# Two PSUM tiles instead of four in the projections, a different place for the last squares, and another split of the output stores

**Profile.** One profiled execution on the slowest core, in us unless ns is written; L12 is line 12 of the kernel. 1 busy time (PEld: TensorE's weight loads), 2 busy tenths in 40 slices (PEclk: granted clock), 3 DMA queues, 4 the chain that ended last, 5 costly groups with the idle time before them and its releaser, 6 DMA issues.

```text
span 2590.0 us, 25006 instructions; the slowest of 8 cores (2586.1 to 2590.0 us)
## 1 busy us (share of the span) xinstructions
PE 2198.3 (85%) x9522; PEld 952.7 (37%) x9712; DVE 951.2 (37%) x1052; ACT 417.0 (16%) x412; POOL 358.2 (14%) x245
## 2 busy tenths in 40 slices
PE   0468749999999999999925865899999999999993
PEld 0123204444444444444402321344444444444440
DVE  2366552222323222332374855322222322222224
ACT  0113121111111111111301212111111111111121
POOL 1111000202112020220010200020202202021100
PEclk9779769999999999999957976899999999999995
DMA  8316102554363644536049502236445264544601
GB/s 151 47 21 98 25 8 41 77 78 70 61 98 54 98 76 66 83 47 106 2 62 213 97 9 33 33 59 98 72 66 87 43 98 73 91 66 65 98 1 65
DMA packets 84115, 177.20 MB, mean 68 GB/s; under 512 B 1824, under 2 KB 2976, under 8 KB 84000
## 3 DMA queue, kind: packets, MB, share of 16 engines
q0 software_dynamic: 79632, 158.61, 40.7%
q1 hardware_dynamic: 4368, 16.99, 2.1%
HBM read 325.81 MB, written 8.39 MB: 129 GB/s over the span
## 4 chain that ended last, share of the span: by engine, by line
PE 80%; DVE 9%; DMA 5%; issue 3%; ACT 2%; DVEq 0%; POOL 0%; ACTq 0%; POOLq 0%; SPq 0%
PE U L289 79%; DMA KV<-xT 4%; DVE B L379 1%; DMA out<-A 1%; DVE X L490 1%; ACT TR L600 1%; DVE X L486 1%; DVE A L648 1%; DVE A L644 1%; PE U L508 1%; DVE D L374 1%; ACT BR L319 1%; DVE B L604 0%; DVE B L463 0%; DVE DK L374 0%
## 5 line engine op out<-in xcount | busy, mean ns | idle before, releaser
L289 PE MATMUL U<-B,W 128*128 128x512 bf16 x6897 | 1548.7, 384 | 221.6 <-DVE B L379 119.8
L289 PEld LDWEIGHTS U<-B,W 128*128 128x128 bf16 x7040 | 690.5, 98 | 1081.0 <-issue 270.1
L618 DVE TENSOR_TENSOR X<-U,X 128x1024 f32<-128x1024 f32 x256 | 313.4, 1224 | 558.8 <-PE U L289 558.8
L600 ACT ACTIVATE TR<-U 128x1024 bf16<-128x1024 f32 x256 | 261.9, 1023 | 1527.3 <-PE U L289 1527.3
L289 PE MATMUL U<-BR,W 128*128 128x512 bf16 x2257 | 499.0, 379 | 5.2 <-DVE B L444 1.4
L289 PEld LDWEIGHTS U<-BR,W 128*128 128x128 bf16 x2304 | 222.8, 98 | 279.9 <-issue 15.1
L570 POOL TENSOR_TENSOR B<-Y1B,WBt 128x1024 bf16<-128x1024 bf16 x112 | 233.7, 2116 | 413.3 <-PE U L289 413.3
L604 DVE TENSOR_TENSOR B<-TR 128x1024 bf16<-128x1024 bf16 x128 | 88.6, 692 | 366.0 <-ACT TR L600 366.0
L604 DVE TENSOR_TENSOR BR<-TR 128x1024 bf16<-128x1024 bf16 x128 | 88.6, 692 | 362.7 <-ACT TR L600 362.7
L281 POOL DMA_DIRECT2D W<-wuT x32 | 28.0, 875 | 640.2 <-PE U L289 640.2
L281 POOL DMA_DIRECT2D W<-wdT x32 | 28.9, 902 | 633.4 <-PE U L289 610.4
(11 more groups left out here) (79 smaller groups left out, 575.3 us busy)
## 6 DMA issues: line engine op xcount, KB each, us to landing
W<-wuT POOLq DMA_DIRECT2D x32, 2048.0 KB, 18.9
W<-wdT POOLq DMA_DIRECT2D x32, 2048.0 KB, 17.0
X<-xT SPq DMA_DIRECT2D x4, 2048.0 KB, 24.2
out<-A SPq DMA_DIRECT2D x4, 2048.0 KB, 11.1
KV<-xT POOLq DMA_DIRECT2D x24, 256.2 KB, 3.8
W<-wkT POOLq DMA_DIRECT2D x2, 2048.0 KB, 24.9
W<-wvT POOLq DMA_DIRECT2D x2, 2048.0 KB, 39.9
W<-wrT POOLq DMA_DIRECT2D x2, 2048.0 KB, 33.7
```

Source lines behind the costliest of these rows:

```text
L289: T.matmul(U[u][0:m_, n * 512:n * 512 + r.shape[-1]], l, r, start=st_, stop=sp))
L600: lambda p_=pr, t2=tr: S.activation(t2[:, :], U[p_][:, 0:HALF], AF.Relu))
L618: lambda c2=cc, p_=pr: V.tensor_tensor(Xv[:, c2, 0:HALF], U[p_][:, 0:HALF], Xv[:, c2, 0:HALF], ALU.add))
```

**Timings so far.**

| what | value |
|---|---|
| timed runs, median of 2 | 2929.46 us (2915.45 to 2943.47) |
| the profiled execution's own time | 2591.85 us |
| its span on the slowest core | 2590.0 us |
| TensorE matmul busy | 2198.3 us (85%) |
| VectorE busy | 951.2 us (37%) |
| ScalarE busy | 417.0 us (16%) |
| GpSimd busy | 358.2 us (14%) |
| mean granted TensorE clock, all cores | 0.924 to 0.926 |

**Computes.**

```python
# attention-like part, scan over time
xk = x * time_mix_k + xx * (1 - time_mix_k)      # xx is x shifted by one token; xv, xr alike
k, v, r = proj(xk, Wk), proj(xv, Wv), proj(xr, Wr)
state = kv_t + exp(time_decay) * state           # kv = k * v
o = r_t * (time_first * kv_t + state)
x = _layernorm(x + (layernorm(out) * ln_g + ln_b) @ Wo.T)
# 8 experts, top 2
h = square(relu((x * w_t) @ wu.T)); acc = acc + h @ wd.T
x = _layernorm(x + acc)
```

**Modification.** The K projection always uses U0 and the V projection U1; before, odd chunks used U2 and U3. The R and the Wo projection alternate between two tiles instead of four. In the last MoE phase the square of each chunk is issued right behind its copy, into B2 instead of BR. In `tail` the store of the second half is split in two, and the stores no longer register as readers of A2 while `tail` writes; their readings are put on A2 after it.

```diff
@@ attn_phase
-                uk = 0 if mc % 2 == 0 else 2
-                uv = 1 if mc % 2 == 0 else 3
-                proj_mms(slots["wk"], B1v, bB1c, mc, pair=uk, w=w)
-                proj_mms(slots["wv"], B2v, bB2c, mc, pair=uv, w=w)
+                proj_mms(slots["wk"], B1v, bB1c, mc, pair=0, w=w)
+                proj_mms(slots["wv"], B2v, bB2c, mc, pair=1, w=w)
...
             for mc in range(KC):
-                pr = mc % 4
+                pr = mc % 2
                 proj_mms(slots["wr"], BRv, bBRc, mc, pair=pr)
...
             for mc in range(KC):
-                pr = mc % 4
+                pr = mc % 2
                 proj_mms(s_wo, B1v, bB1c, mc, pair=pr)
@@ moe_phase
+            final = next_pro is None
...
+                        if final:
+                            ln_sq(Y1B, bY1c, B2, bB2c, cc, dve=False)
...
-            for mc in range(KC):
-                ln_sq(Y1B, bY1c, BR, bBRc, mc, dve=False)
+            if not final:
+                for mc in range(KC):
+                    ln_sq(Y1B, bY1c, BR, bBRc, mc, dve=False)
...
-            ln_reduce(Y1B, bY1c, BR, bBRc)
+            if final:
+                ln_reduce(Y1B, bY1c, B2, bB2c)
+            else:
+                ln_reduce(Y1B, bY1c, BR, bBRc)
@@ tail
+                gs = []
+
+                def odma(c0, c1):
+                    g = Buf("A2g")
+                    g.w = bA2.w
+                    go = Buf("OUTg")
+                    P.op("sync", [go], [g],
+                         lambda h=half_idx, a=c0, b=c1: SY.dma_start(
+                             out_r[:, a:b, h * HALF:(h + 1) * HALF],
+                             A2v[:, a:b, :]), dma=True)
+                    gs.append(g)
...
                     if mc == 3:
-                        P.op("sync", [bOUT], [bA2],
-                             lambda h=half_idx: SY.dma_start(
-                                 out_r[:, 0:4, h * HALF:(h + 1) * HALF],
-                                 A2v[:, 0:4, :]), dma=True)
-                P.op("sync", [bOUT], [bA2],
-                     lambda h=half_idx: SY.dma_start(
-                         out_r[:, 4:8, h * HALF:(h + 1) * HALF],
-                         A2v[:, 4:8, :]), dma=True)
+                        odma(0, 4)
+                    elif mc == 5:
+                        odma(4, 6)
+                odma(6, 8)
+                for g in gs:
+                    for s, v in g.r.items():
+                        if bA2.r.get(s, 0) < v:
+                            bA2.r[s] = v
```

More of the change, by code:

```diff
@@ L406, in attn_phase @@
                 kvt, bkv = KVS[mc % 2], bKV[mc % 2]
-                uk = 0 if mc % 2 == 0 else 2
-                uv = 1 if mc % 2 == 0 else 3
-                proj_mms(slots["wk"], B1v, bB1c, mc, pair=uk, w=w)
-                proj_mms(slots["wv"], B2v, bB2c, mc, pair=uv, w=w)
+                proj_mms(slots["wk"], B1v, bB1c, mc, pair=0, w=w)
+                proj_mms(slots["wv"], B2v, bB2c, mc, pair=1, w=w)
                 tr, btr = TRS[mc % 2], bTR[mc % 2]
[L412 to L417, removed]
+                P.op("scalar", [bdk], [bU[0]],
+                     lambda d=dk, w2=w: S.activation(d[:, 0:w2], U[0][:, 0:w2],
+                                                     AF.Copy))
+                P.op("scalar", [btr], [bU[1]],
+                     lambda t2=tr, w2=w: S.activation(t2[:, 0:w2], U[1][:, 0:w2],
+                                                      AF.Copy))
                 P.op("gpsimd", [bkv], [btr, bdk],
```

**Predicted.** TensorE was taken to bind in the projections, VectorE and output transfers at the turn of the halves, a serial chain at the end. Plus 2, minus 2 and minus 16 gave about minus 16 us: 2912 us, range 2880 to 2942.

**Outcome.** About level: a run takes 0.39% less time than it did.

| | median, us | runs |
|---|---|---|
| before | 2593.32 | 12 |
| changed | 2582.96 | 13 |

The ratio is 0.9961, with a 95% interval of 0.9951 to 0.9971: 7.5 to 12.7 us faster, about 10 of 2593. That is within 2%. In some executions one die (four cores of the chip) or both show a lower granted clock and take some per cent longer, the two timed runs of before shown ahead (2915.45 and 2943.47 us) among them; the ratio leaves such executions out. The profiled execution took 2583.93 us.

What follows compares the result with a forecast made beforehand.

Steps and rivals of the forecast that it cites:

- The level: Whole kernel: timed runs 13% above the profiled one, about the same saving expected there, giving 2912 us.
- together minus 16: Kernel end: seven squares under the matmuls minus 6.7, the tail's 6.99 us store wait gone, smaller last store minus 2.3.
- Plus 2 us in each half: R stage, two tiles: third group wants U0 after 6.9 us, VectorE's first copy ends at 8.9, so TensorE waits.
- That is 3.9 back, less the 2 above: Second half's R stage: earlier scans bring its 34.4 us back to 30.5, less the two-tile wait of 2 us.
- Plus 1.5 (estimate): Turn of the halves: the earlier stores compete with the load of Wv, costing 1.5 us.
- Minus 1.6: Turn of the halves: TensorE no longer waits 1.60 us for the tail's read of U2.
- The sum: Whole kernel: plus 2, minus 2, minus 16, so about minus 16 us in the profiled 2590 us, or 0.6%.
- The rival: Two tiles cost about 2.4 us in each of 24 projection steps: plus 58, about 2970 us; slower by over 2% 0.03.

**Why the prediction was right in direction and wrong in level and size.**

The main cause of the measured outcome: the new end of the kernel gives about 19 us, and the use of two PSUM tiles takes about 10 back. With the new end alone the kernel took 0.9925 of the time before (0.9906 to 0.9945). With the new stores of the first half added it took 0.9924 (0.9898 to 0.9950), and with the two tiles added to that, which is the whole change, 0.9961 (0.9951 to 0.9971). Two tiles put into the kernel before cost 9 us (1.0035, 1.0020 to 1.0050), but for a partly different reason, told below; that the product with 0.9925 is 0.9960 is in part luck.

**The level: the step that failed.** The prediction put the kernel at 2912 us, range 2880 to 2942, because it started from the 2929 us of the two timed runs ("the timed runs are 13% above the profiled one, and I expect about the same saving there"). It took those as the level and the profiled 2592 us as the exception. It was the other way round: the median of twelve runs of before is 2593 us, and the changed kernel's is 2583. This step alone put the time outside the range; minus 16 from 2592 would have given 2576. A profiled execution that took 11.5% less than the timed ones, with all cores within 4 us of each other, was a hint of a lower level, and the prediction gave it no weight.

**The end, "together minus 16": right.** On the mean of the cores the stretch from the last addition of the sum to the last product of the tail went from 57.2 to 41.9 us, and from there to the end of the span from 7.3 to 5.1: minus 17.6. Of the 15.3, about 7.2 are the tail's wait for the store (6.9 to 7.5 us by core before, now gone). Another 7.7 lie between the last addition and the first copy of the sums, 14.2 us on every core before and 6.5 after. The forecast had 6.7 there, for seven squares. The other 1.0, and 0.4 before the second copy, the sums gained because the clock no longer fell: from the last addition to the second copy of the sums the mean granted clock was 0.68 to 0.69 on every core before and is 1.00 on every core after. Eight of the sum matmuls took 3.62 us before (core 2) and 1.89 after.

**"Plus 2 us in each half" for the two tiles: mechanism right, size wrong.** The wait was forecast at about 2 us and is 1.99 to 2.00 us on all eight cores, in both halves. What was missing is what such a wait does next. On five of eight cores the granted clock fell behind it in the first half, and 96 matmuls took 22.57 instead of 20.88 us, 1.7 us more; in the second half this came on one core. The first half's stage grew by 3.2 us on the mean (30.46 to 33.66). With three tiles in this projection alone there was neither wait nor fall, and the stage was back at 30.46 us in both halves, the kernel at 0.9931. The Trainium skill, page "TensorE: Matmul & The Clock Gate", section "HAM oscillation — how this bites in real kernels", says that idle gaps of TensorE bring the lower clock back, but the gaps it gives for that are longer than this one. By that section the wait should cost its own length and no more. Here a wait of 2.0 us cost 1.7 us beyond it on five cores of eight, and the measurement decides.

**"That is 3.9 back, less the 2 above" for the second half's R stage: wrong.** The 3.9 us were the excess of one core, the slowest, whose stage took 34.4 us. Over the eight cores the stage took 31.9, so only 1.4 were to be had, and the two tiles took more: it ended at 32.8. Even the 1.4 were not there in every execution: with the new end alone, and tiles and first-half stores as before, the stage took 30.45 us on every core. What the prediction did see is that the earlier stores bring the scans forward, but that is worth something mainly with two tiles. With two tiles and the old stores the stage took 39.35 us, TensorE waiting 2.7 to 9.1 us; with four tiles the kernel took the same with new and old stores in the first half (0.9924 and 0.9925). The new stores mostly repair what the two tiles would break. What keeps the scans late is shown too. The old store holds back the first of them; behind it many ran beside a multiplication of GpSimd and took 4.3 us instead of 2.35: 36 of 128 before, 44 with two tiles alone, and none in the changed kernel.

**"Plus 1.5 (estimate)" for Wv: mechanism right, too small.** From the first K to the first V matmul it took 2.8 us more, and the wait for Wv grew from 13.5 to 16.3 us on the mean. With the stores of chunks 4 to 7 left out and the loads of X held back until Wv had landed, the wait was 13.05 us. The Trainium skill, page "DMA: Bandwidth & Descriptors", section "Queues, rings and completion order", says that each DMA engine takes turns between the queues that have work for it; by that rule stores that run beside a load slow it, and the trace agrees (16.3 us with them, 13.05 without).

**"Minus 1.6" for the hold on U2: right.** TensorE's wait for the tail's last read of that tile was 1.25 to 3.1 us by core, mean 2.1, and is gone; the stretch from the first V to the first R matmul lost 2.6.

**The sum.** Forecast minus 16, measured minus 10 (7.5 to 12.7). In the profiled spans the misses are: the first half's tiles 1.2, the second half's R stage 2.8 (plus 0.9 instead of minus 1.9), Wv 1.3; against them the end and the hold on U2, 2.6 better. Those leave about 13 of the 16. Another 2 us lie in the rest of the kernel. The second half's Wo projection with its layernorms, for one, moved by up to 2.1 us between the profiled kernels. Over both halves this part took about 1 us more with two tiles in Wo than with four, which is less than it moves by itself, so no cost is shown there and none of that size is excluded. Also open is a part of the cost of two tiles within the change: the kernels with three and four tiles are 0.30 and 0.37% faster (8 and 10 us), but the two stages show only 5.6 us. The intervals are wide enough for that, and no run settles it.

The rival, an emptying of 2.4 us in each of 24 projection steps, did not come. In K/V ScalarE empties one tile while TensorE fills the other, and no wait for it is seen there; in the R stage the wait comes once in each half; and with two tiles kept in K/V and Wo but three in R, the kernel was as fast as with four everywhere (0.9931 and 0.9924). The two halves hold 48 such steps and not 24 (eight each of K/V, R and Wo), so if all were meant the rival was priced at half.

**What to carry to other kernels.**

The number of PSUM tiles has to cover the time until the engine that empties them first gets to it, not only its rate. Here VectorE's first copy ends 8.9 us after the stage starts and a group takes 3.45 us, so three tiles cover it and two do not, though VectorE needs only 2.5 us for each group. Read the length of a stage from all cores before it is put in a sum, since the slowest core's may be its own accident. Where timed runs and the profiled execution are 13% apart, settle which is the level before a time is forecast: here that step mattered more than every term of the sum. When an experiment leaves out a transfer, look at what moves up into its place.

**What the runs showed of the hardware that was not expected.**

- A wait of 2.0 us of TensorE between two dense stretches was enough for the granted clock to fall to the lower level behind it on five of eight cores in the first half (window means of 0.83 to 0.92), and cost 1.7 us there. On the other three, the same wait cost nothing more. In the profiles of the other three kernels with two tiles it was again five of eight, but not the same five; in the second half of the changed kernel it was one. What decides which cores is not shown.
- The scan takes 2.35 us by itself and 4.3 us when GpSimd's multiplication of 2.13 us starts 0.03 us behind it, nearly the sum of the two, as these rows of two tiles alone show (timeline, core 1, second half):

```profile
1442.53 4.31 DVE L422 TENSOR_TENSOR_SCAN A<-DEC,STATE,KV 128x1024 f32<-128x1024 f32 x1 [0.17 <-DVE A L431]
1442.56 2.13 POOL L417 TENSOR_TENSOR KV<-TR,DK 128x1024 bf16<-128x1024 bf16 x1 [4.00 <-DVE A L431]
```

  Where the multiplication started a little later, it was the one that waited: the scan kept its 2.35 us and the multiplication took 4.17 (the kernel before, timeline, core 1):

```profile
1447.70 2.35 DVE L424 TENSOR_TENSOR_SCAN A<-DEC,STATE,KV 128x1024 f32<-128x1024 f32 x1 [0.17 <-DVE A L433]
1447.81 4.17 POOL L419 TENSOR_TENSOR KV<-TR,DK 128x1024 bf16<-128x1024 bf16 x1 [4.08 <-ACT TR L416]
```

  The backlog thus feeds itself. In the first pair both waited for the same VectorE instruction (line 431) and so started together; the scan then took nearly twice as long, and the next pair met again. Where there is no backlog, the multiplication waits for ScalarE's copy instead and is done before the scan starts (206.10 and 208.34 us on core 1 of the changed kernel). The Trainium skill, page "SBUF — State Buffer", section "SBUF: two separate sides", describes a port pair that VectorE and GpSimd lock for a whole instruction, while the other waits; the lengths in both traces agree.
